# Splitting the conversion of a weight matrix into two column halves between two matmul stages of an AdaLN block, with the second stage reordered to match

## The edit

aux2 is cast and subtracted in two halves of 512 columns. ScalarE casts the first half once the 12th unit of the first product is done (it no longer waits for all 16) and the second half after the 16th; VectorE subtracts the first half between the evictions of units 11 and 12, and the second after that of unit 15. The second product runs its units for column half 0 first (eight of them), then half 1, with waits to match, the PSUM banks' included. `s_rowm` grows from two to four pieces, so that ScalarE may run four pieces ahead of their stores. The remaining lines of the diff renumber waits.

```diff
--- before.py
+++ after.py
@@ -128,7 +128,7 @@
             B3l = s_woutT_lo
             WCSh = s_winT_hi
             WCSl = s_winT_lo
-            s_rowm = sb2("s_rowm", [2, 1024])
+            s_rowm = sb2("s_rowm", [2, 2048])
             u5 = sem("u5")
             u6 = sem("u6")
 
@@ -139,8 +139,12 @@
             T1T_UNITS = ([(j, 0) for j in range(8)]
                          + [(j, 1) for j in range(8)])
             AVAIL = [2] * 4 + [5] * 4 + [7] * 8
+            WC_UNITS = ([(j, 0) for j in range(8)]
+                        + [(j, 1) for j in range(8)])
             V_ORDER = (["suba1h0", "subwth0", "ev0", "ev1", "suba1h1", "ev2",
-                        "subwth1"] + [f"ev{p}" for p in range(3, 16)] + ["a2sub"]
+                        "subwth1"] + [f"ev{p}" for p in range(3, 12)]
+                       + ["a2subh0"] + [f"ev{p}" for p in range(12, 16)]
+                       + ["a2subh1"]
                        + [f"wce{m}" for m in range(16)] + ["cph", "cpl"])
             V2 = {nm: i + 1 for i, nm in enumerate(V_ORDER)}
             EMIT_LOG.append(("__BLOCK__", "bar", "", 0))
@@ -169,7 +173,7 @@
                         L = 2 * k
                         W(sy, "sync",
                           u2 if L == 0 else u3,
-                          V2["a2sub"] if L == 0 else 31 + L)
+                          V2["a2subh1"] if L == 0 else 31 + L)
                         I(sy.dma_start(
                             out=B1[:, 0:3, :],
                             in_=wmod_h[k * 128:(k + 1) * 128, 0:3072].rearrange(
@@ -193,14 +197,18 @@
                     I(sc.activation(B3h[:, :, 512:1024], B1[:, :, 512:1024],
                                     AF.Identity), "scalar", u5)
                     W(sc, "scalar", u6, 48)
+                    W(sc, "scalar", u3, 12)
+                    I(sc.activation(B2h[:, :, 0:512], B1[:, :, 0:512],
+                                    AF.Identity), "scalar", u5)
                     W(sc, "scalar", u3, 16)
-                    I(sc.activation(B2h[:], B1[:], AF.Identity), "scalar", u5)
+                    I(sc.activation(B2h[:, :, 512:1024], B1[:, :, 512:1024],
+                                    AF.Identity), "scalar", u5)
                     W(sc, "scalar", u3, 48)
                     for n in range(12):
-                        if n >= 2:
-                            W(sc, "scalar", u4, 48 + 16 * (n - 2))
+                        if n >= 4:
+                            W(sc, "scalar", u4, 48 + 16 * (n - 4))
                         I(sc.activation(
-                            s_rowm[:, (n % 2) * 512:(n % 2) * 512 + 512],
+                            s_rowm[:, (n % 4) * 512:(n % 4) * 512 + 512],
                             pb[n % 6][(n // 6) * 32:(n // 6) * 32 + 2, :],
                             AF.Identity), "scalar", u5)
 
@@ -233,10 +241,17 @@
                                                B1[:, :, 512:1024],
                                                B3h[:, :, 512:1024], ALU.subtract),
                               "vector", u2)
-                        elif nm == "a2sub":
+                        elif nm == "a2subh0":
                             W(ve, "vector", u5, 6)
-                            I(ve.tensor_tensor(B2l[:], B1[:], B2h[:],
-                                               ALU.subtract), "vector", u2)
+                            I(ve.tensor_tensor(B2l[:, :, 0:512], B1[:, :, 0:512],
+                                               B2h[:, :, 0:512], ALU.subtract),
+                              "vector", u2)
+                        elif nm == "a2subh1":
+                            W(ve, "vector", u5, 7)
+                            I(ve.tensor_tensor(B2l[:, :, 512:1024],
+                                               B1[:, :, 512:1024],
+                                               B2h[:, :, 512:1024], ALU.subtract),
+                              "vector", u2)
                         elif nm == "cph":
                             W(ve, "vector", u3, 32)
                             ve.drain()
@@ -255,7 +270,7 @@
                                                ALU.subtract), "vector", u2)
                         else:
                             m = int(nm[3:])
-                            j, n = m // 2, m % 2
+                            j, n = WC_UNITS[m]
                             W(ve, "vector", u3, 16 + m + 1)
                             hi = WCSh[:, j, n * 512:(n + 1) * 512]
                             lo = WCSl[:, j, n * 512:(n + 1) * 512]
@@ -282,10 +297,13 @@
                                 first = False
                         I(last, "tensor", u3)
                     for m in range(16):
-                        j, n = m // 2, m % 2
-                        w = V2["a2sub"]
+                        j, n = WC_UNITS[m]
+                        w = max(V2["a2subh0" if n == 0 else "a2subh1"],
+                                V2[f"ev{7 if j < 4 else 15}"])
                         if m >= 2:
                             w = max(w, V2[f"wce{m-2}"])
+                        else:
+                            w = max(w, V2[f"ev{14 + m}"])
                         W(te, "tensor", u2, w)
                         last = None
                         first = True
@@ -325,18 +343,18 @@
                         L = 2 * k + 1
                         W(gp, "gpsimd",
                           u2 if L == 1 else u3,
-                          V2["a2sub"] if L == 1 else 31 + L)
+                          V2["a2subh1"] if L == 1 else 31 + L)
                         I(gp.dma_start(
                             out=B1[:, 3:6, :],
                             in_=wmod_h[k * 128:(k + 1) * 128, 3072:6144]
                             .rearrange("p (a c) -> p a c", a=3)), "gpsimd",
                           d1, 16)
                     for n in range(12):
-                        W(gp, "gpsimd", u5, 6 + n + 1)
+                        W(gp, "gpsimd", u5, 7 + n + 1)
                         W(gp, "gpsimd", u4, 32 + 16 * n)
                         I(gp.dma_start(
                             out=modscr[:, n * 512:(n + 1) * 512],
-                            in_=s_rowm[:, (n % 2) * 512:(n % 2) * 512 + 512]),
+                            in_=s_rowm[:, (n % 4) * 512:(n % 4) * 512 + 512]),
                           "gpsimd", u4, 16)
                     W(gp, "gpsimd", u4, 16 * 14)
             G["u1"] = 16 * 6; G["u2"] = len(V_ORDER); G["u3"] = 48
@@ -366,7 +384,7 @@
                 (s_GB, None, modscr[0, 5 * D:6 * D]),
                 (s_BIASC, None, fbias_h),
             ]
-            b1 = G["u1"]; b2 = G["u2"]; b3 = G["u3"]; b4 = G["u4"]; b5 = 18
+            b1 = G["u1"]; b2 = G["u2"]; b3 = G["u3"]; b4 = G["u4"]; b5 = 19
             u7 = sem("u7")
             winT_r = winT_h.rearrange("(k p) e -> p k e", p=128)
             woutT_r = woutT_h.rearrange("(k p) e -> p k e", p=128)
```

## The program it belongs to

```python
def reference(x, w_in, b_in, a, b, w_out, b_out, weight, aux1, aux2, bias, c, wmod):
    mod = (silu(c) @ wmod).reshape(16, 6, 1, 1024)
    sa, ca, ga, sb, cb, gb = (mod[:, i] for i in range(6))
    ga, gb = keep_sign_with_at_least_0_25(ga), keep_sign_with_at_least_0_25(gb)
    h = layernorm(x) * (1 + ca) + sa          # x is 16 x 4096 x 1024, float32
    x = x + ga * attn(h)                      # attn: h w_in^T + b_in, scan
                                              # s = sigmoid(a) s + b h_t, s w_out^T + b_out
    h = layernorm(x) * (1 + cb) + sb
    return x + gb * tanh(h @ weight @ aux1 @ aux2 + bias)
```

## The kernel as it stood

| | |
|---|---|
| time, median of 3 | 2939.84 us |
| time of the profiled execution | 2949.46 us |
| its span (slowest core, core 3) | 2947.9 us |
| spans of the 8 cores | 2918.3 to 2947.9 us |
| TensorE (PE) busy | 2603.1 us, 88% |
| VectorE (DVE) busy | 1421.3 us, 48% |
| ScalarE (ACT) busy | 772.6 us, 26% |
| granted TensorE clock, by core | 0.919 to 0.932 |

### Its profile

The page is one execution under the profiler, slowest core; times in us unless marked ns, Lnnn a source line. Parts: engine busy times, 40 slices in busy tenths (PEclk is TensorE's granted clock), DMA queues, the critical chain, the costliest instruction groups (busy, mean ns, idle before and its releaser), DMA issues.

```text
span 2947.9 us, 36742 instructions; the slowest of 8 cores (2918.3 to 2947.9 us)
## 1 busy us (share of the span) xinstructions
PE 2603.1 (88%) x14300; PEld 1444.3 (49%) x14300; DVE 1421.3 (48%) x2011; ACT 772.6 (26%) x1289; POOL 41.6 (1%) x69
## 2 busy tenths in 40 slices
PE   5798338999999999999999999999999999999995
PEld 2341015555555555555555555555555555555552
DVE  3330135555555555555555455555555555555543
ACT  2000042322222333332232222223322322233321
POOL 0000100000000000000000000000000000000000
PEclk9899758999999999999997899999999999999997
DMA  5106350000000000000000010000000000000000
GB/s 172 43 0 220 109 151 1 29 29 29 29 29 29 28 20 24 17 29 29 30 29 29 29 51 29 29 29 29 29 29 30 29 29 29 20 25 18 27 15 29
DMA packets 41191, 119.00 MB, mean 40 GB/s; under 512 B 14480, under 2 KB 14609, under 8 KB 38972
## 3 DMA queue, kind: packets, MB, share of 16 engines
q1 hardware_dynamic: 27708, 58.90, 6.3%
q0 software_dynamic: 13312, 57.75, 5.3%
HBM read 81.44 MB, written 35.20 MB: 40 GB/s over the span
## 4 chain that ended last, share of the span: by engine, by line
PE 61%; DVE 11%; ACT 6%; issue 4%; DVEq 3%; DMA 1%; ACTq 0%; POOL 0%; POOLq 0%; SPq 0%
PE pb L818 24%; PE pb L793 22%; PE pb L770 9%; PE pb L750 6%; DVE sy_t L687 2%; ACT sLNxm L863 2%; DVE s_s1a L615 2%; ACT su L876 2%; ACT sLNxm L853 1%; DVE sx L710 1%; DVE stmp L704 1%; DVE sx L714 1%; DVE s_s1b L646 1%; DVEq L648 1%; DVEq L617 1%
## 5 line engine op out<-in xcount | busy, mean ns | idle before, releaser
L727 DVE TENSOR_TENSOR sy_t<-pb,s_BIASC 128x512 f32<-128x512 f32 x128 | 82.5, 686 | 502.5 <-PE pb L818 502.5
L770 PE MATMUL pb<-shi,s_winT_hi 128*128 128x256 bf16 x2048 | 269.0, 275 | 59.6 <-ACT su L876 55.1
L818 PE MATMUL pb<-s_Wc_hi,shi 128*128 128x512 bf16 x1024 | 284.8, 428 | 9.4 <-DVE slo L678 9.4
L770 PE MATMUL pb<-slo,s_winT_hi 128*128 128x256 bf16 x2048 | 269.3, 275 | 0.0
L770 PE MATMUL pb<-shi,s_winT_lo 128*128 128x256 bf16 x2048 | 269.2, 275 | 0.0
L834 ACT ACTIVATE sLNxm<-sx 128x1024 f32<-128x1024 f32 x128 | 135.1, 1056 | 472.0 <-DMA sx<-x 438.1
L704 DVE TENSOR_TENSOR stmp<-pb,s_GA 128x512 f32<-128x512 f32 x128 | 88.6, 692 | 348.8 <-PE pb L793 331.4
L770 PEld LDWEIGHTS pb<-shi,s_winT_hi 128*128 128x128 bf16 x2048 | 197.7, 98 | 105.6 <-issue 75.8
L818 PE MATMUL pb<-s_Wc_lo,shi 128*128 128x512 bf16 x1024 | 248.7, 387 | 0.0
L687 DVE TENSOR_TENSOR_SCAN sy_t<-s_A,scarry,su 128x256 f32<-128x256 f32 x256 | 185.2, 744 | 130.2 <-ACT su L876 124.8
L793 PE MATMUL pb<-s_woutT_hi,shiY 128*128 128x512 bf16 x1024 | 246.7, 385 | 1.4 <-DVE sloY L678 1.4
(11 more groups left out here) (123 smaller groups left out, 2479.3 us busy)
## 6 DMA issues: line engine op xcount, KB each, us to landing
sx<-x SPq DMA_DIRECT2D x32, 1024.0 KB, 5.7
out<-sx POOLq DMA_DIRECT2D x32, 1024.0 KB, 4.5
B<-wmod SPq DMA_DIRECT2D x8, 1536.0 KB, 6.5
B<-wmod POOLq DMA_DIRECT2D x8, 1536.0 KB, 7.6
B<-a SPq DMA_DIRECT2D x2, 2048.0 KB, 11.6
B<-wT POOLq DMA_DIRECT2D x2, 2048.0 KB, 13.8
B<-a SPq DMA_DIRECT2D x1, 4096.0 KB, 14.9
B4b<-woutT POOLq DMA_DIRECT2D x2, 2048.0 KB, 8.6
```

The lines of the kernel that those rows point to most:

```text
L727: E.inc(s_b47, lambda tb=tb, n=n: ve.tensor_tensor(sy_flat[:, tb * D + n * 512:tb * D + (n + 1) * 512], pb[4 + 2 * tb + n][:], s_BIASC[:, ...
L770: st=(m == 1), sp=(m == nmm): te.matmul(p[:, 0:CH], wt[:, kk, i * 128:(i + 1) * 128], at[:, kk, :], start=st, stop=sp))
L818: te.matmul(p[:], at[:, kk, tb * 128:(tb + 1) * 128], wt[:, kk, n * 512:(n + 1) * 512], start=st, stop=sp))
```

## A guess before measuring

The prediction took TensorE's wait for the serial aux2 conversion between the products, alike on all cores, as time that setup and end inherit. Its terms, 16.0 + 2.4 = 18.4 us, gave 2921.4; it predicted 2922 us, range 2914 to 2931.

## On the chip

The kernel now needs 0.58% less time.

The changed kernel takes 2924.88 us (median of all its runs), and its ratio to the kernel before is 0.9942, with a 95% interval of 0.9929 to 0.9956: 0.58% of 2939.84 us, about 17 us (13 to 21), less.

What follows compares the result with a forecast made beforehand.

Steps and rivals of the forecast that it cites:

- The gap: Between the two setup products: TensorE's wait for the aux2 cast and subtraction is removed, worth 16.0 us.
- unit 12's eviction: First product, VectorE: ends near 103.7 us, just ahead of unit 14 needing its bank at about 104.3; no new stall.
- the second half's users: Second product: the second half is done near 123 us and its users come some 40 us later.
- The slow first unit: Unit 0 of the second product: 7.65 us against the steady 5.18, a restart after idling; 2.4 us more go.
- The order of the units: Second product: no separate size given; the second half's users were put some 40 us after its conversion.
- The row buffer: Stores of mod: widening brings nothing, as each store waits 1.62 us for the one before, not for ScalarE.
- The rival: Denser setup costs granted clock later: 0.008 lost on the slowest core, 18 us, leaves 2940; 0.08 same, 0.02 slower.

## Looking back

### Why the prediction was right

The forecast was 2922 us (from a sum of 18.4 us less), and about 17 us less was measured. The cause: TensorE no longer waits 16.07 us for a serial cast and subtraction between the two setup products, and the second product no longer starts slowly, which cost it another 2.6 us. The interval of the measured gain is 13 to 21 us, so the totals alone couldn't have told a sum of 18.4 from one of 14; what bears the mechanism out is that the terms were measured one by one.

**The gap.** It was priced at 16.0 us. The kernel before had TensorE idle for 16.07 us while ScalarE cast aux2 (7.03 us) and VectorE subtracted (8.69). With the halves, the second product started at 115.6 us on the mean core instead of 131.8, which is 16.2. The forecast also had to show that the conversion of the first half fits in without a new stall. Each product is made of 16 units of 24 matmuls, which write to two PSUM banks in turn, so VectorE must have emptied a unit's bank before the unit after the next begins. The fit read out of the eviction times was tight but held: unit 12's eviction, delayed by the first half's subtraction, was done 0.6 us before unit 14 needed its bank, and the same margin was left at unit 2 of the second product. One reading was off without consequence: the second half's users were put some 40 us behind its conversion, and came 33 us behind it (156.93 - 123.89, core 1).

**The slow first unit.** The forecast took the slow first unit of the second product for a restart after the idle stretch, and priced it at 2.4 us: 7.65 us against a steady 5.18. The second product took 87.5 us before and 84.9 after on the mean core, 2.6 us. It belongs to the same cause: with only idle TensorE replaced by 70 matmuls that nobody reads, in the kernel before, the granted clock of the gap stayed at 1.00 (0.62 before), unit 0 took 5.18 us, and the stage behind started 2.6 us earlier. The Trainium skill, in "TensorE: Matmul & The Clock Gate" (Part 1: The HAM clock gate), says that the array falls to 1.2 GHz when idle and must be busy for a while before it has 2.4 GHz again; by that page the first matmuls after the gap are slow and the later ones aren't, and the traces agree: the first eight took 3.57 us, and the second and third eight, in the kernel before on core 3:

```profile
...
134.26 2.72 PE L295 MATMUL pb<-B2l,s_Wc_hi 128*128 128x512 bf16 x8
136.82 1.89 PE L295 MATMUL pb<-B2h,s_Wc_lo 128*128 128x512 bf16 x8
...
```

**The order of the units.** The forecast took it for granted that the split and the order work together. Measured apart, the split with the old, alternating order still left 3.21 us of idle TensorE before the second unit, its second product took 90.1 us instead of 84.9, and the main loop started 4.1 us later than with the new order. At the start of the `mod` matmuls, 13.6 us of the 18.9 gained there come with the split alone, and 5.3 from letting the half that is ready feed the first eight units.

**The row buffer.** The forecast gave it nothing, because each store waits for the store before it and not for ScalarE. Alone the wider buffer gave a ratio of 0.9982 (0.9953 to 1.0012), and the change without it 0.9934 (0.9911 to 0.9957), no less than the whole change's 0.9942. ScalarE ran four pieces ahead instead of two (its first four evictions at 317.88 come in one run, then it waits for a store), but the stores kept their pace. Kernel after, ScalarE and then GpSimd:

```profile
...
317.88 2.02 ACT L210 ACTIVATE s_rowm<-pb 2x512 f32<-2x512 f32 x4 [198.51 <-PE pb L327]
320.79 0.59 ACT L210 ACTIVATE s_rowm<-pb 2x512 f32<-2x512 f32 x1 [0.90 <-DMA modscr<-s_rowm]
322.94 0.59 ACT L210 ACTIVATE s_rowm<-pb 2x512 f32<-2x512 f32 x1 [1.56 <-DMA modscr<-s_rowm]
...
```
```profile
...
321.25 0.50 POOL L355 DMA_DIRECT2D modscr<-s_rowm  x1 [1.63 <-DMA modscr<-s_rowm]
323.37 0.51 POOL L355 DMA_DIRECT2D modscr<-s_rowm  x1 [1.62 <-DMA modscr<-s_rowm]
...
```

One store of 4 KB every 2.12 us, each issued after the one before had landed: the pace is set by the wait of GpSimd for its own store, not by the supply. The Trainium skill, in "DMA: Bandwidth & Descriptors" (Anatomy of one DMA), gives about 2.0 us as the part of a transfer that doesn't grow with its bytes; the period of these stores, 0.50 us of issue and 1.62 of wait, agrees.

**The rival.** The strongest way to no gain was that a denser setup costs granted clock in the main loop. It didn't: the main loop's median core took 2485.2 us before and 2484.9 after, and 2485.1 with the gap filled by matmuls. Each of these is one execution.

**What is left of the sum.** At the start of the `mod` matmuls the gain is 18.9 us, the two terms together. At the start of the main loop it is 17.1. Between the two lie the `mod` matmuls, which wait for loads of `wmod`, and their time scatters more than that: in the mean over the cores it was 108.9 us before, 110.3 after, and 108.1 to 111.3 in the other four kernels. So the missing 1.8 us can't be told from this scatter, and no run was made to settle it. Averages over more executions show no shortfall: the mean span of a core was 2931.8 us over 10 executions of the kernel before (run beside the experiments) and 2911.6 over 11 after, 20.2 us less (18.6 by the medians), with a standard deviation between executions of 5.8 us before and 2.4 after.

### What to carry to other kernels

When a conversion stands in series between two matmul stages, look for the last reader of each part of its destination: here half of it was free four units before the stage ended, and the conversion of that half fitted into the slack of ScalarE and VectorE. Order the consumer so that it uses the ready half as long as possible, or part of the wait comes back, here 3.21 us of it. The gap on TensorE cost its length and then a slow restart, 2.6 us on 16; matmuls put into the gap gave back the restart alone. A deeper buffer in front of a queue that waited for each of its own transfers did nothing.

### What the runs showed of the hardware that was not expected

The same short wait can cost the clock or not. With aux2 converted in halves but the units of the second product in their old, alternating order, all eight cores had the same 3.21 us of idle TensorE. It left the next eight matmuls at 1.89 us on core 1 and stretched them to 3.27 to 3.57 on the other seven; over the second product core 1 took 88.2 us and core 2 91.1. The Trainium skill, in "TensorE: Matmul & The Clock Gate" (Part 1: The HAM clock gate), says that the window in which activity is judged is free-running, not reset by the kernel. Cores that come to the wait at slightly different times would then meet it at different points, which is a reading of these rows and wasn't tested.

The stage of the `mod` matmuls differs from core to core by nearly as much as the whole change gains: 101.9 to 116.4 us before, and 101.2 to 119.4 with the gap filled. In the kernel after, the waits of TensorE for the loads (us in total, times, longest), on core 1 and then core 4:

```profile
...
PE pb L327 <- DMA B<-wmod: 29.6, 8, 6.3
...
```
```profile
...
PE pb L327 <- DMA B<-wmod: 22.6, 13, 3.0
...
```

the granted clock of the stage (the number after those of POOL), again core 1 and core 4:

```profile
...
200.00:318.00 118.00, 87.73 (x192) 15.26 (x192) 4.60 (x3) 0.12 (x1) 3.71 (x7) 0.87 0.54 187
...
```
```profile
...
199.00:306.00 107.00, 83.94 (x192) 15.11 (x190) 4.02 (x2) 0.40 (x1) 3.72 (x7) 0.98 0.61 206
...
```

and single pieces of it:

```profile
...
279.81 11.21 PE L327 MATMUL pb<-B,s_silc 128*2 128x512 f32 x24 [6.26 <-DMA B<-wmod]
...
309.50 8.28 PE L327 MATMUL pb<-B,s_silc 128*2 128x512 f32 x12 [3.73 <-DMA B<-wmod]
...
```
```profile
...
210.35 6.71 PE L327 MATMUL pb<-B,s_silc 128*2 128x512 f32 x12 [2.91 <-DMA B<-wmod]
...
265.58 5.31 PE L327 MATMUL pb<-B,s_silc 128*2 128x512 f32 x12 [2.95 <-DMA B<-wmod]
...
292.14 5.31 PE L327 MATMUL pb<-B,s_silc 128*2 128x512 f32 x12 [0.61 <-DMA B<-wmod]
300.19 5.31 PE L327 MATMUL pb<-B,s_silc 128*2 128x512 f32 x12 [2.74 <-DMA B<-wmod]
...
```

With waits up to 6.26 us core 1 had a clock of 0.87, and its last twelve matmuls took 8.28 us after a wait of 3.73; core 4, whose waits stayed at 3.0 us or less, had 0.98, and its last twelve took 5.31 us. The stage took 117.5 us on the one and 106.9 on the other: 7.0 us more of waiting and 3.6 us more of matmul. So the core that waits longer for its loads also has the slower matmuls, but the length of a wait doesn't tell the clock by itself: on core 4 twelve matmuls took 6.71 us after a wait of 2.91, and 5.31 after one of 2.95. Why the loads come later on one core wasn't looked into. From the slowest core of one execution each, the change could have been read as worth 4.8 us at the first eviction behind this stage (322.65 on core 3 before, 317.88 on core 1 after); only the mean over the cores shows its 17.
